# Softplus rearranged over three engines, feed-forward roundings moved, orders and banks laid out anew

**Profile.** How to read it: one execution, slowest core, us unless ns; L and a number is a source line. 1 busy time by engine, 2 the same in 40 slices (tenths; PEclk the granted TensorE clock), 3 DMA queues, 4 the chain that set the end, 5 groups by cost and what they waited for, 6 DMA issues and landing times.

```text
span 368.3 us, 6291 instructions
## 1 busy us (share of the span) xinstructions
PE 298.6 (81%) x1714; PEld 167.9 (46%) x1714; DVE 301.1 (82%) x772; ACT 286.5 (78%) x596; POOL 201.6 (55%) x190
## 2 busy tenths in 40 slices
PE   0099966995688897886879689899999999998784
PEld 0144422323246362325553337574856774666443
DVE  3037899979979999999899997973557598899997
ACT  2349999867799889899995989865657996897663
POOL 6753035983586955747978739546103334247460
PEclk9999995799999999998999999999999999999869
DMA  6993000000000000000000000000000000000012
GB/s 156 112 285 86 1 2 0 0 3 0 0 2 1 1 2 0 2 0 2 1 0 4 0 0 4 3 0 2 1 3 2 2 1 2 13 13 21 12 36 84
DMA packets 7135, 7.88 MB, mean 21 GB/s; under 512 B 1643, under 2 KB 6138, under 8 KB 7098
## 3 DMA queue, kind: packets, MB, share of 16 engines
q1 hardware_dynamic: 5464, 5.71, 5.2%
q0 software_dynamic: 768, 1.57, 3.3%
q10 hardware_dynamic: 866, 0.17, 0.2%
HBM read 5.87 MB, written 1.57 MB: 20 GB/s over the span
## 4 chain that ended last, share of the span: by engine, by line
PE 33%; DVE 20%; issue 17%; POOL 15%; ACT 13%; DMA 1%; DVEq 0%; ACTq 0%; POOLq 0%
PE bank L1014 5%; POOL du L1871 4%; POOL pair L1877 3%; DVE arena L2210 3%; PE bank L1146 3%; PE bank L1115 3%; PE bank L1195 3%; PE bank L1159 3%; POOL arena L1865 3%; PE bank L1020 2%; PE bank L1181 2%; POOL arena L1883 2%; DVE arena L2223 2%; PE bank L1118 2%; DVE pair L2180 2%
## 5 line engine op out<-in xcount | busy, mean ns | idle before, releaser
L1014 PE MATMUL bank<-ring,win 128*128 128x512 f32 x96 | 51.9, 676 | 17.4 <-ACT ring L384 5.6
L2180 DVE SCALAR_TENSOR_TENSOR pair<-bank,cw,pair 128x504 f32<-128x504 f32 (+2 forms) x72 | 51.1, 737 | 9.5 <-ACT pair L337 7.2
L1883 POOL TENSOR_TENSOR arena<-arena 128x512 f32<-128x512 f32 x24 | 37.0, 1546 | 31.7 <-DVE arena L2223 19.2
L1865 POOL TENSOR_TENSOR arena<-arena,dl 128x512 f32<-128x512 f32 x24 | 32.6, 1364 | 36.1 <-DVE dl L2172 34.3
L1096 PE MATMUL bank<-wout,pair 128*128 128x192 f32 x192 | 37.7, 353 | 7.5 <-DVE arena L2204 2.6
L1096 PEld LDWEIGHTS bank<-wout,pair 128*128 128x128 f32 x192 | 34.0, 205 | 13.2 <-issue 4.7
L1014 PEld LDWEIGHTS bank<-ring,win 128*128 128x128 f32 x96 | 18.5, 211 | 43.6 <-issue 20.0
L1871 POOL TENSOR_TENSOR du<-dl,pair 128x512 f32<-128x512 f32 x24 | 32.1, 1349 | 2.7 <-DVE dmin L2189 2.7
L2210 DVE TENSOR_TENSOR_SCAN arena<-arena 128x512 f32<-128x512 f32 x24 | 31.2, 1309 | 0.0
L1877 POOL TENSOR_TENSOR pair<-pair,arena 128x512 f32<-128x512 f32 x24 | 30.2, 1276 | 0.0
L1902 POOL TENSOR_TENSOR pair<-pair,gout 128x512 f32<-128x512 f32 x16 | 20.8, 1300 | 11.4 <-DVE pair L2390 5.8
(11 more groups left out here) (175 smaller groups left out, 832.4 us busy)
## 6 DMA issues: line engine op xcount, KB each, us to landing
out<-h SPq DMA_DIRECT2D x16, 96.0 KB, 1.6
win<-in_w SPq DMA_DIRECT2D x2, 384.0 KB, 3.8
arena<-ffn_in_t SPq DMA_DIRECT2D x1, 768.0 KB, 8.1
wout<-out_w SPq DMA_DIRECT2D x2, 288.0 KB, 3.5
win_rest<-in_w SPq DMA_DIRECT2D x2, 192.0 KB, 3.5
arena<-ffn_out_t SPq DMA_DIRECT2D x1, 384.0 KB, 9.1
wa<-w_qkv SPq DMA_DIRECT2D x1, 384.0 KB
h<-emb,idx POOLq DMA_INDIRECT x16, 5.6
```

Of the source, the lines that this page charges most:

```text
L1014: nc.tensor.matmul(bank[:, IN_BANKS[j][m], :], win[:, j // NG, m * P:(m + 1) * P], xtr[:, j % 2, i, :], start=True, stop=False)
L1865: nc.gpsimd.tensor_tensor(relu_s[:, c, :], relu_s[:, c, :], dl[:, j % NG, c, :], ALU.subtract).then_inc(rest_done, 1)
L1883: nc.gpsimd.tensor_tensor(yv[:, c, :], yv[:, c, :], bx[:, c, :], ALU.add).then_inc(yv_done, 1)
L2180: nc.vector.scalar_tensor_tensor(acc, seqs(bank[:, IN_BANKS[j][c], :])[:, :, 0:LEN - tap], cw[:, j // NG, c, TAPS - 1 - tap:TAPS - tap], a ...
```

**Starting point.**

| | us |
|---|---|
| median of 3 timed runs | 371.95 (369.56 to 372.29) |
| span of the profiled execution (its own time as far as the profile gives it) | 368.3 |
| VectorE (DVE) busy | 301.1 (82%) |
| TensorE (PE) busy | 298.6 (81%) |
| ScalarE (ACT) busy | 286.5 (78%) |
| GpSimd (POOL) busy | 201.6 (55%) |

**Task.**

```python
x = emb[input_ids]
for i in range(2):                       # Mamba blocks, inner width 384, 16 states
    xr, res = split(rmsnorm(x) @ in_proj)
    xr = silu(causal_conv4(xr) + conv_b)
    dt, B, C = split(xr @ x_proj)        # 12, 16, 16 columns
    delta = softplus(dt @ dt_proj + dt_b)
    y = selective_scan(xr, delta, -exp(A_log), B, C, D)   # h = exp(delta A) h + delta B x; y = C h + x D
    x = x + (y * silu(res)) @ out_proj
h = x + attention(layernorm(x))          # 12 heads of 16, weights relu(1 + s + s*s/2), normalised
# feed-forward: n = rmsnorm(layernorm(h)); q = clip(round(n * 127/max|n|)); up, gate = q @ ternary(w_in)
# y = silu(gate) * up; again rmsnorm, round to 127 levels, @ ternary(w_out)
out = h + ffn(layernorm(h))
```

**Modification.**

- Softplus: the positive part (ScalarE) and the step `1 + e` (ScalarE) go. The logarithm takes `e` with a bias of 1 and writes SBUF. The error `(e + 1) - 1` is a new GpSimd step, `grow`; VectorE's `error` becomes `base`, `max(s, 0) + e`, in the bank. GpSimd's `rest` subtracts `grown` from the log, and `delta` adds both.
- The product of B and C sits on partitions 64 to 79 now instead of 0 to 15, and the three spreads (B, C, product) are one step from three row groups.
- `round_input` and `round_hidden` move from VectorE to ScalarE, as an Identity with a scale and a bias.
- The order of every engine's list, TensorE's explicit waits and all bank tables are new. The number of transposes and projections is the same.

```diff
-B_AT, C_AT, XM = 0, 32, 125
+B_AT, C_AT, G_AT, XM = 0, 32, 64, 125
...
-T_BANKS = ((0, 1), (4, 5), (7, 3), (5, 1), (7, 1), (7, 0), (1, 1), (4, 5))
+T_BANKS = ((0, 1), (4, 0), (2, 1), (6, 2), (7, 5), (7, 5), (4, 7), (0, 7))
...
-        not_first = sb("not_first", [NS, P])
+        not_first = sb("not_first", [G_AT + NS, P])
...
+        grown = sb("grown", [P, CI, GT])
...
-            def positive_part(j, c):
-                act.wait_ge(s_ready, 3 * j + 3)
-                if j:
-                    act.wait_ge(delta_ready, 3 * (j - 1) + c + 1)
-                nc.scalar.activation(relu_s[:, c, :], bank[:, S_BANKS[j][c], :], ACT.Relu).then_inc(relu_done, 1)
...
-            def one_plus(j, c):
+            def logarithm(j, c):
                 act.wait_ge(exp_done, 3 * j + c + 1)
-                act.wait_ge(relu_done, 3 * j + c + 1)
-                nc.scalar.activation(bank[:, S_BANKS[j][c], :], dl[:, j % NG, c, :], ACT.Identity,
-                                     bias=1.0).then_inc(u1_done, 1)
-
-            def logarithm(j, c):
-                act.wait_ge(err_done, 3 * j + c + 1)
-                nc.scalar.activation(bank[:, S_BANKS[j][c], :], bank[:, S_BANKS[j][c], :], ACT.Ln).then_inc(ln_done, 1)
+                if j:
+                    act.wait_ge(delta_ready, 3 * (j - 1) + c + 1)
+                nc.scalar.activation(log_s[:, c, :], dl[:, j % NG, c, :], ACT.Ln, bias=1.0).then_inc(ln_done, 1)
...
+            def round_input(s):
+                act.wait_ge(step1_ready, s + 1)
+                nc.scalar.activation(xg[:, s % SG, :], xg[:, s % SG, :], ACT.Identity, scale=step1[:, s:s + 1],
+                                     bias=pos_rne[:, :]).then_inc(x_rounded, 1)
+
+            def round_hidden(s):
+                act.wait_ge(step2_ready, s + 1)
+                nc.scalar.activation(yg[:, s % SG, :], yg[:, s % SG, :], ACT.Identity, scale=step2[:, s:s + 1],
+                                     bias=pos_rne[:, :]).then_inc(y_rounded, 1)
...
-            def spread_b(j):
+            def spread_bcg(j):
                 pe.wait_ge(dbl_ready, j + 1)
+                pe.wait_ge(bc_ready, j + 1)
                 nc.tensor.matmul(bank[:, B_BANKS[j], :], picked0[B_AT:B_AT + NS, :], dbl[B_AT:B_AT + NS, j % 2, :],
                                  start=True, stop=True).then_inc(b_ready, 1)
-
-            def spread_cg(j):
-                pe.wait_ge(dbl_ready, j + 1)
-                pe.wait_ge(bc_ready, j + 1)
                 nc.tensor.matmul(bank[:, C_BANKS[j], :], picked0[C_AT:C_AT + NS, :], dbl[C_AT:C_AT + NS, j % 2, :],
                                  start=True, stop=True).then_inc(c_ready, 1)
-                nc.tensor.matmul(bank[:, G_BANKS[j], :], not_first[:, :], bc[:, j % 2, :],
+                nc.tensor.matmul(bank[:, G_BANKS[j], :], not_first[G_AT:G_AT + NS, :], bc[G_AT:G_AT + NS, j % 2, :],
                                  start=True, stop=True).then_inc(g_ready, 1)
...
+            def grow(j, c):
+                pool.wait_ge(exp_done, 3 * j + c + 1)
+                nc.gpsimd.tensor_scalar(grown[:, c, :], dl[:, j % NG, c, :], 1.0, 1.0, ALU.add,
+                                        ALU.subtract).then_inc(grown_done, 1)
+
             def rest(j, c):
-                pool.wait_ge(err_done, 3 * j + c + 1)
-                pool.wait_ge(relu_done, 3 * j + c + 1)
-                nc.gpsimd.tensor_tensor(relu_s[:, c, :], relu_s[:, c, :], dl[:, j % NG, c, :],
+                pool.wait_ge(grown_done, 3 * j + c + 1)
+                pool.wait_ge(ln_done, 3 * j + c + 1)
+                nc.gpsimd.tensor_tensor(log_s[:, c, :], log_s[:, c, :], grown[:, c, :],
                                         ALU.subtract).then_inc(rest_done, 1)
...
-            def error(j, c):
-                g = j % NG
-                dve.wait_ge(u1_done, 3 * j + c + 1)
-                nc.vector.scalar_tensor_tensor(dl[:, g, c, :], bank[:, S_BANKS[j][c], :], 1.0, dl[:, g, c, :],
-                                               ALU.subtract, ALU.subtract).then_inc(err_done, 1)
+            def base(j, c):
+                dve.wait_ge(exp_done, 3 * j + c + 1)
+                s_bank = bank[:, S_BANKS[j][c], :]
+                nc.vector.scalar_tensor_tensor(s_bank, s_bank, 0.0, dl[:, j % NG, c, :], ALU.max, ALU.add)\
+                    .then_inc(base_done, 1)
...
-            def round_input(s):
-                dve.wait_ge(step1_ready, s + 1)
-                nc.vector.tensor_scalar(xg[:, s % SG, :], xg[:, s % SG, :], step1[:, s:s + 1], RNE, ALU.mult,
-                                        ALU.add).then_inc(x_rounded, 1)
...
-            def round_hidden(s):
-                dve.wait_ge(step2_ready, s + 1)
-                nc.vector.tensor_scalar(yg[:, s % SG, :], yg[:, s % SG, :], step2[:, s:s + 1], RNE, ALU.mult,
-                                        ALU.add).then_inc(y_rounded, 1)
...
```

More of the change, by code:

```diff
@@ L59 @@
[L59 to L68, removed]
@@ L1343, in _ @@
-            spread_b(3)
-            pe.wait_ge(conv[0], 15)
+            pe.wait_ge(sz_ready, 13)
+            project_out(1, 0)
+            pe.wait_ge(p_done, 9)
+            project_out(1, 1)
+            pe.wait_ge(delta_ready, 11)
+            project_in(4, 2)
+            project_rest(4, 2)
+            pe.wait_ge(h_added, 3)
+            project_out(2, 0)
+            pe.wait_ge(conv[0], 15)
+            project_out(2, 1)
+            pe.wait_ge(conv[1], 15)
+            pe.wait_ge(conv[2], 15)
@@ new lines, in _ @@
+            project_up(1, 0)
+            pe.wait_ge(x_out, 6)
+            turn_sums(6)
+            pe.wait_ge(h_added, 16)
+            turn_sums(7)
+            pe.wait_ge(sg_ready, 1)
+            pe.wait_ge(y_done, 1)
+            project_qk(2, 0)
+            pe.wait_ge(h_att, 5)
+            pe.wait_ge(sg_ready, 2)
+            project_qk(2, 1)
+            pe.wait_ge(h_att, 6)
+            pe.wait_ge(y_done, 2)
+            project_v(2)
+            pe.wait_ge(q_out, 10)
+            turn_attention(6)
@@ new lines, in _ @@
+            turn_attention(7)
+            pe.wait_ge(k_out, 5)
+            pe.wait_ge(q_out, 12)
+            scores(8)
+            pe.wait_ge(v_out, 6)
+            scores(9)
+            pe.wait_ge(att_out, 8)
+            pe.wait_ge(sq_ready, 25)
+            scores(10)
+            pe.wait_ge(sq_ready, 26)
+            turn_input(2)
+            pe.wait_ge(sq_ready, 27)
+            values(8)
+            pe.wait_ge(sq_ready, 28)
+            project(6)
+            pe.wait_ge(sq_ready, 29)
@@ new lines, in _ @@
+            pe.wait_ge(nm_out, 12)
+            turn_sums(11)
+            pe.wait_ge(h_att, 9)
+            project_up(4, 1)
+            pe.wait_ge(qxt_ready, 6)
+            project_up(4, 0)
+            pe.wait_ge(h_att, 10)
+            project_up(5, 1)
+            pe.wait_ge(attn_ready, 11)
+            pe.wait_ge(sg_ready, 4)
+            project_qk(3, 0)
+            pe.wait_ge(attn_ready, 12)
+            turn_hidden(0)
+            pe.wait_ge(y_done, 4)
+            turn_hidden(1)
+            pe.wait_ge(qxt_ready, 7)
@@ L2003, in _ @@
             gate(4, 2)
-            step_times_input(5, 1)
             step_times_input(5, 2)
             root_inverse_in(7)
+            grow(6, 0)
+            grow(6, 1)
             rest(6, 0)
+            grow(6, 2)
             rest(6, 1)
+            rest(6, 2)
+            step_times_input(6, 0)
+            step_times_input(6, 1)
+            root_inverse(0)
+            step_times_input(6, 2)
+            ones_columns(0)
             add_first(5, 0)
@@ L2011, in _ @@
             add_first(5, 2)
-            step_times_input(6, 0)
-            rest(6, 2)
             gate(5, 0)
@@ L2016, in _ @@
             gate(5, 2)
-            root_inverse(0)
-            ones_columns(0)
-            step_times_input(6, 1)
-            step_times_input(6, 2)
+            grow(7, 0)
+            rest(7, 0)
+            grow(7, 1)
+            grow(7, 2)
+            rest(7, 1)
+            rest(7, 2)
             add_first(6, 0)
@@ L2454, in _ @@
             b_times_c(0)
-            error(0, 0)
-            raise_squares(3)
             convolve(2, 0, 1)
             convolve(2, 0, 2)
-            delta(0, 0)
-            convolve(2, 1, 1)
-            error(0, 1)
+            convolve(2, 1, 1)
+            convolve(2, 1, 2)
+            convolve(2, 1, 3)
+            convolve(2, 0, 3)
+            base(0, 0)
+            delta(0, 0)
+            base(0, 1)
+            base(0, 2)
+            convolve(2, 2, 1)
+            convolve(2, 2, 2)
@@ L2462, in _ @@
+            convolve(2, 2, 3)
             b_times_c(1)
-            convolve(2, 0, 3)
-            convolve(2, 1, 2)
-            error(0, 2)
-            convolve(2, 1, 3)
             delta(0, 1)
-            input_times_b(0, 0)
             delta(0, 2)
             largest_shortfall(0)
+            base(1, 0)
+            base(1, 1)
+            base(1, 2)
+            raise_flag(0)
```

(322 more changed lines are left out.)

1914 lines of the change are left out of this document (815 added, 1099 removed).

**Predicted.** VectorE was taken to pace the scanned chunks (38.25 of 40 us) and to be busiest in the tail, with TensorE nearly full from 240 to 320 us. 371.95 - 3 + 1 - 4 = 366 us, range 355 to 377.

**Outcome.** Slower: a run takes 2.7% more time than it did.

The changed kernel took 381.8 us (381.1 to 382.36) against 372.12 us for the kernel before. The ratio is 1.0266, with a 95% interval of 1.0212 to 1.032: slower. The profiled execution took 381.65 us, with a span of 379.4 us.

A forecast was written before the change was run, and what follows sets the result against it.

The forecast's parts named there:

- the 1 us for GpSimd's new step: Scan stage: 24 new GpSimd steps, at most 33 us, keep GpSimd (about 36 of 40 us) under VectorE; only 1 us charged.
- The way that was named for the other side, with 380 us: Chunks: GpSimd becomes pacer, late rests delay delta about 1.5 us a chunk, tail gives nothing; slower by over 1%: 0.20.
- The 3 us in the scan stage: Scan stage and pipeline filling: VectorE's 3.4 us wait ahead of delta and a shorter chain at filling return 3 us.
- slack only: Scan stage: about 29 us of softplus work leaves ScalarE but nothing leaves VectorE, so most of it buys no time.
- The 4 us in the feed-forward: Tail, from 320 us on: moving some 12 hidden roundings from VectorE to ScalarE gives back about 4 us.
- The orders and banks, priced at nothing: Whole kernel: the new orders, and the three spreads from separate row groups, were priced at nothing, with a wide range.

**Why the prediction was wrong.**

The prediction was 366 us, by three terms: 3 us gained in the scan stage and its filling, 1 us charged for the new GpSimd step, 4 us gained in the feed-forward. The measured time was 381.8 us against 372.12 before.

**The step that failed is the 1 us for GpSimd's new step.** The step forms (e + 1) - 1 over 128x512, 24 times. It was bounded by the mean of the subtraction beside it, 1364 ns, which gives 33 us; it took 2024 ns each, 48.3 us, the longest of GpSimd's 128x512 steps. And it was taken for harmless as long as GpSimd stayed less busy than VectorE, with VectorE's own instructions as long as before. With the step alone taken out of the changed kernel (the subtraction behind it then reads e itself) the time was 370.28 us, so the step costs 11.5 us. That is the main cause of the measured outcome, and more than all of the loss of 9.7 us; it is so by the ratios to the kernel before, too, 2.9% against 2.7%.

**How it costs.** VectorE's scan and skip (x * D + y) both have two inputs in SBUF. They became longer, on an engine that was busy 179 of the 193 us of the scan stage before. In the trace a skip or scan that begins inside one of GpSimd's two-input steps ends about where that step's end plus its own length puts it: 1.2 us becomes 2.2. The Trainium skill states this in "SBUF — State Buffer", section "Who interferes with whom": VectorE's second read port is shared with GpSimd, an instruction with two SBUF inputs contends with a GpSimd instruction that reads SBUF, and whoever holds it keeps it for the whole instruction. For GpSimd's two-input steps the traces agree (1.2 us to 2.2).

Scans and skips took 50.5 us in sum before the change and 67.0 after (scan 1309 and 1606 ns on average, skip 809 and 1230). With the new GpSimd step alone taken out they took 58.0. So 9.0 of the 16.5 us go with the new step, and 7.5 with the new orders. The step also made delta, the sum that ends the softplus, wait for GpSimd: 5.9 us, and nothing with the step out. In the scan stage the new step costs 9.8 us, of which VectorE's busy time is 8.4 and its idle time 1.4.

How full GpSimd is does not give the number of lengthened steps. Before the change it was busy 131 of the 193 us of the scan stage, and 4 of the 24 scans and 2 of the 24 skips were clearly lengthened (scan above 1350 ns, skip above 850). After it was busy 180 of 204 us, and 11 scans and 16 skips were. But in the new orders without the new step it was busy 128 of 194 us, and 8 scans and 10 skips were; and in the old orders with the new step 179 of 228 us, and only 4 scans and 5 skips. Of the 27 long ones of the changed kernel, 25 lie beside GpSimd's two-input steps and 2 beside the new step alone. So the new step, which reads one input, does most of its harm by where it puts the others. That is read from the traces; no run shows it by itself.

With the skips alone replaced by a step with one SBUF input, and the new GpSimd step kept, the time was 370.97 us: 10.8 us came back, with the same steps in GpSimd's list, and delta's wait for GpSimd stayed at 5.4 us. This shows that the meeting of two-input steps of the two engines costs time up to the end of the kernel, and that GpSimd's list by itself does not hold the kernel at 381.8 us. GpSimd's busy time in the stage fell as well, by 6.2 us, and VectorE's by 13.6; which of the two brought the time back was not parted. That run leaves out D * x and its step is 1.7 us shorter in sum by its kind; neither is near 10.8 us.

**The way that was named for the other side, with 380 us,** had the time nearly right and the mechanism only in part. It said that each late subtraction would delay delta. Delta waited 5.9 us for it, against 1.5 before and nothing with the new step out; VectorE's longer scans and skips, which it does not have, are 9.0 us of the new step's price. It also gave the tail no gain, where 3.0 us came. In the old orders, however, that way was the real one: the new softplus alone took 405.54 us there, with delta waiting 27.2 us, and 380.0 us without the new step.

**The 3 us in the scan stage** and its filling did not come, although the wait that they were to come from went. With the GpSimd step taken out VectorE idles 0.2 us ahead of delta, against 3.4 before, but the stage is 194.2 us against 193.0, as scans and skips take 7.5 us more in the new orders. The first delta starts 2.0 us later than before in that run. With the new softplus in the old orders, and without the step, it started 1.7 us earlier; so the filling did gain, and the new orders took it back. ScalarE, with 48 steps fewer, is busy 137 us in the stage, 165 before; that most of this would be slack only, the prediction had seen.

**The 4 us in the feed-forward** were nearly right: behind the last skip the kernel needs 119.2 us against 122.2. The move is worth more than that in these orders: with the roundings put back on VectorE the kernel took 389.58 us, 7.8 us more. A rounding of 128x512 took 820 ns on ScalarE, not 690.

**The orders and banks, priced at nothing,** were not neutral. With the same softplus and the roundings on VectorE, the old orders took 405.54 us and the new 389.58. Without the new GpSimd step little of that is left: 380.0 us in the old orders, and about 378 in the new, an estimate from 370.28 and the 7.8 us of the roundings. And the new orders lay more of VectorE's two-input steps beside GpSimd's: even without the new step their scans and skips have means of 1459 and 1003 ns. Whether orders exist that avoid this was not tried. Nor is it settled what the new step would cost on VectorE in a list laid out for it: put there, ahead of the step max(s, 0) + e of the same tile in the new list, the kernel took 392.35 us.

**What to carry to other kernels.**

Before work is put on an idle GpSimd, look for VectorE instructions with two SBUF inputs in the same stage, and for GpSimd's two-input steps that the new work will push beside them. Price it by the lengthening of those instructions and not by whether GpSimd stays under the busiest engine. Here the new step lengthened a scan by 0.15 us and a skip by 0.23 on average (1459 to 1606 ns, 1003 to 1230), and the new orders by about as much again (from 1309 and 809). The same step in the old orders lengthened them hardly at all and cost more, by a wait: so what it costs has to be read for each order. Where a rise in an engine's busy time comes with the same number of instructions, look at the mean of one, shape by shape, ahead of any wait.

**What the runs showed of the hardware.**

- GpSimd's add-and-subtract with constants over 128x512 float32 has one input and took 1.93 us at the median (the profile's GpSimd times are rough); its steps with two inputs and one operation took 1.27 to 1.28 us. The same add-and-subtract took VectorE 0.42 us.
- Not every GpSimd step lengthens VectorE's alike. In the changed kernel a skip that lay wholly inside the one-input add-and-subtract took 732 ns and that step 1927, both undisturbed, while skips beside two-input steps took up to 1839 ns. The undisturbed skip began 0.51 us after the GpSimd step. One that began 0.16 us after such a step took 994 ns, so by these two the step stands in VectorE's way only early on. It was itself lengthened when a scan was under way as it began: up to 2853 ns, and 3672 ns in the old orders, with a skip and a scan one after the other beside it. The Trainium skill, in the section on the shared port named above, says that a two-input instruction contends with a GpSimd instruction that reads SBUF, and for the whole instruction; for this step the measured skip differs from it, and why is open.
- VectorE's rounding, with one SBUF input and constants, took 477 ns at the median and up to 1534 ns, so it too can be held up, by what was not looked into.
